# Row sums of the fake-quantised softmax: maximum folded into turned scores, wide exponents, sums by a product with one column of ones

**Trace summary.** How to read it: one execution, slowest core, us unless ns; L and a number is a source line. 1 busy time by engine, 2 the same in 40 slices (tenths; PEclk the granted TensorE clock), 3 DMA queues, 4 the chain that set the end, 5 groups by cost and what they waited for, 6 DMA issues and landing times. The chain is left out here.

```text
span 7874.4 us, 175620 instructions
## 1 busy us (share of the span) xinstructions
PE 6105.8 (78%) x58872; PEld 3938.4 (50%) x58872; DVE 4174.1 (53%) x7888; ACT 3572.5 (45%) x9034; POOL 2375.2 (30%) x3452
## 2 busy tenths in 40 slices
PE   3788878887887989999999882237783227699999
PEld 2555545553333667777777551124452114444454
DVE  4078867776886113443444456767666767611111
ACT  0156644444554114443444338976426986511111
POOL 0067755554554000000000345531245541111110
PEclk9789989997555999999999995559996559899999
DMA  4400001111000541111111123322233322200000
GB/s 140 142 1 0 0 26 44 45 46 30 0 0 18 189 155 36 37 36 40 36 37 37 67 92 107 110 81 71 84 133 107 113 92 71 72 9 9 9 9 12
DMA packets 353752, 461.48 MB, mean 59 GB/s; under 512 B 119680, under 2 KB 229312, under 8 KB 353376
## 3 DMA queue, kind: packets, MB, share of 16 engines
q1 hardware_dynamic: 353632, 459.90, 18.8%
HBM read 264.71 MB, written 195.05 MB: 58 GB/s over the span
## 5 line engine op out<-in xcount | busy, mean ns | idle before, releaser
L2067 ACT ACTIVATE junk<-ps,bias,const 128x128 bf16<-128x128 f32 x2048 | 959.3, 1347 | 6.1 <-DVE bias L2021 6.0
L2067 ACT ACTIVATION_READ_ACCUMULATOR junk<-ps,bias,const 128x1 f32 x2048 | 937.3, 1093 | 0.0
L2096 PE MATMUL ps<-kT,qT 32*128 32x128 bf16 x2048 | 155.4, 302 | 675.9 <-ACT qT L2080 440.0
L2003 POOL TENSOR_SCALAR nat<-nat,const 128x288 f32<-128x288 f32 x384 | 545.1, 1429 | 407.9 <-DMA nat<-qkv_dram 392.3
L2331 PE MATMUL ps<-actT,wu 128*128 128x512 f32 x1152 | 515.9, 600 | 3.4 <-ACT actT L2313 3.4
L2096 PEld LDWEIGHTS ps<-kT,qT 32*128 32x128 bf16 x2048 | 88.2, 125 | 743.1 <-ACT junk L2067 702.7
L2304 ACT ACTIVATE gel<-ps,bu 128x512 f32<-128x512 f32 x144 | 92.0, 684 | 808.1 <-PE ps L2338 808.1
L2018 DVE TENSOR_REDUCE negm<-ps 128x8 f32<-128x1024 f32 x256 | 313.5, 1224 | 254.3 <-PE ps L2096 254.0
L2617 POOL COPY row<-x 128x288 f32 (+1 forms) x128 | 54.8, 429 | 1295.3 <-PE ps L2729 1294.9
L351 POOL TENSOR_TENSOR row<-row,gain 128x288 f32<-128x288 f32 x320 | 254.3, 795 | 526.8 <-DVE row L346 526.8
L2670 ACT ACTIVATE P<-ps 128x2048 f32<-128x2048 f32 x128 | 240.4, 1878 | 352.3 <-PE ps L2713 352.3
(11 more groups left out here) (286 smaller groups left out, 15824.7 us busy)
## 6 DMA issues: line engine op xcount, KB each, us to landing
qkv_dram<-nat SPq DMA_DIRECT2D x128, 432.0 KB, 2.4
nat<-qkv_dram SPq DMA_DIRECT2D x128, 432.0 KB, 3.3
v_dram<-vs SPq DMA_DIRECT2D x96, 512.0 KB, 3.0
q_dram<-hd SPq DMA_DIRECT2D x128, 384.0 KB, 2.4
hd<-q_dram SPq DMA_DIRECT2D x128, 256.0 KB, 2.6
kt_dram<-ks SPq DMA_DIRECT2D x96, 256.0 KB, 2.2
hv<-v_dram SPq DMA_DIRECT2D x128, 136.0 KB
hd<-v_dram SPq DMA_DIRECT2D x64, 256.0 KB, 2.7
```

The source lines that it names most:

```text
L2003: last = g.tensor_scalar(r, r, const[:, 3 + m:4 + m], const[:, 8 + m:9 + m], ALU.mult, ALU.max)
L2067: last = act.activation(junk[:, n, :], ps[:, 2 * h + b_, 128 * c:128 * c + 128], ACT.Exp, bias=bias[:, u, n:n + 1], scale=const[:, 6:7], a ...
L2096: last = pe.matmul(ps[:, j, 128 * c:128 * c + 128], qT[r, u, c, :], kT[r, u, c, :], start=True, stop=True, skip_group_check=True)
```

**Starting point.**

- median of 3 runs: 7885.44 us
- the profiled execution's own time: 7876.14 us
- its span: 7874.4 us
- TensorE (PE), weight loads (PEld): busy 6105.8 us (78%), 3938.4 us (50%)
- VectorE (DVE): busy 4174.1 us (53%)
- ScalarE (ACT): busy 3572.5 us (45%)
- GpSimd (POOL): busy 2375.2 us (30%)
- mean granted TensorE clock: 0.854
- first instruction of the exponents' line (L2067), and last: 4752.7 us, 6463.7 us

**Task.**

```python
def _fake_quant(x, n_bits, always_zero=False):
    levels = float(2 ** n_bits - 1)
    if always_zero:
        delta = jax.lax.stop_gradient(jnp.max(x) / levels)
        zp = jnp.float32(0.0)
    ...
    xq = jnp.clip(_ste_round(x / delta) + zp, 0.0, levels)
    return (xq - zp) * delta

def _quant_attention(x, ctx, Wq, Wk, Wv, Wo, bo):
    ...
    q = _fake_quant(q, NBITS)
    k = _fake_quant(k, NBITS)
    v = _fake_quant(v, NBITS)
    scale = 1.0 / np.sqrt(HD).astype(np.float32)
    scores = jnp.einsum('bhqd,bhkd->bhqk', q, k) * scale
    probs = jax.nn.softmax(scores, axis=-1)
    probs = _fake_quant(probs, SMBITS, always_zero=True)
    out = jnp.einsum('bhqk,bhkd->bhqd', probs, v)
    ...
```

**Change tried.** The pass computes its scores twice. The first set, query rows by keys, is reduced by VectorE to the negated maximum of each row, in one instruction for all 16 heads. GpSimd splits that maximum into three bfloat16 parts and writes them into three spare channels of the query, against which the key has ones. TensorE turns the query with these channels, and ScalarE copies it from PSUM. The second set of scores is computed turned, keys by query rows, with the maximum already subtracted, so that one exponent covers eight heads (128x1024), into a float32 tile. TensorE sums over the keys with one product per head: the exponents are held in TensorE and multiplied with one column of ones. Bias, accumulators and the small copies of sums and maxima go; one of GpSimd's three clips goes to VectorE; both copies of turned queries and keys are ScalarE's. The loop is unrolled by four instead of two, with a look-ahead of four. The core of the diff (the loads and stores on SyncE, which only follow the new look-ahead, are left out):

```diff
-summed = count("summed", 2)
+summed = count("summed")
...
+    def rounds(eng, body):
+
+        def flags(i):
+            return [0 <= i + d < B for d in (4, 3, 2, 1, 0, -1)]
+        for i in range(-4, 4):
+            body(i, i % 4, *flags(i))
+        with eng.Fori(0, (B - 8) // 4) as r:
+            for u in range(4, 8):
+                body(r * 4 + u, u % 4, True, True, True, True, True, True)
+        for i in range(B - 4, B + 1):
+            body(i, i % 4, *flags(i))
+
     with ExitStack() as st:
         nat = sb(st, "nat", [128, 2, 3 * C])
-        hd = sb(st, "hd", [128, 2, 3 * H, HP], BF16)
-        qT = sb(st, "qT", [128, 2, 4, 128], BF16)
-        kT = sb(st, "kT", [128, 2, 4, 128], BF16)
-        negm = sb(st, "negm", [128, 2, 16])
-        bias = sb(st, "bias", [128, 2, 16])
-        rsum = sb(st, "rsum", [128, 2, 16])
-        junk = sb(st, "junk", [128, 16, 128], BF16)
+        hd = sb(st, "hd", [128, 4, 3 * H, HP], BF16)
+        qT = sb(st, "qT", [128, 4, 128], BF16)
+        kT = sb(st, "kT", [128, 4, 4, 128], BF16)
+        mT = sb(st, "mT", [128, 4, 128], BF16)
+        left = sb(st, "left", [128, 4, 4])
+        P = sb(st, "P", [128, 2, 16, 128])
+        ones = sb(st, "ones", [128, 1])
         sums = sb(st, "sums", [128, B, 16])
         negs = sb(st, "negs", [128, B, 16])
+
+        def at(ap, i):
+
+            r = ap[:, i:i + 1, :] if type(i) is int else ap[:, bass.ds(i, 1), :]
+            return r.rearrange("p a (j c) -> p (a j) c", c=4)
 
...
             @block.gpsimd
             def _(g):
+                g.memset(ones[:], 1.0)
                 link(g, g.memset(hd[:], 0.0))
                 link(g, g.memset(hd[:, :, H:2 * H, D:D + 3], 1.0))
 
-                def body(i, u, N, F, S, A, T_):
-                    if F:
-                        g.wait_ge(*qkv_in.after(i + 2))
+                def body(i, z, N4, N, F, S, A, T_):
+                    k, y = i + 1, (z + 1) % 4
+                    if N:
+                        g.wait_ge(*qkv_in.after(i + 3))
                         hold(g)
-                        for m in range(3):
-                            r = nat[:, u, C * m:C * m + C]
+                        for m in range(2):
+                            r = nat[:, (z + 1) % 2, C * m:C * m + C]
                             last = g.tensor_scalar(r, r, const[:, 3 + m:4 + m], const[:, 8 + m:9 + m], ALU.mult, ALU.max)
                         last.then_inc(clip_lo.up(), 1)
-                sweep(g, body)
+                    if S:
+                        col = hd[:, y, 0:H, D:D + 3].rearrange("p (c j) d -> p j c d", j=4)
+                        g.wait_ge(*maxed_all.after(k))
+                        hold(g)
+                        g.wait_ge(*qk_turned.after(k))
+                        hold(g)
+                        g.wait_ge(*qkv_out2.after(k))
+                        hold(g)
+                        g.tensor_copy(col[:, :, :, 0], at(negs, k)).then_inc(part1.up(), 1)
+                        g.wait_ge(*part1.after(k))
+                        hold(g)
+                        g.tensor_tensor(left[:], at(negs, k), col[:, :, :, 0], ALU.subtract).then_inc(part2.up(), 1)
+                        g.wait_ge(*part2.after(k))
+                        hold(g)
+                        g.tensor_copy(col[:, :, :, 1], left[:]).then_inc(part3.up(), 1)
+                        g.wait_ge(*part3.after(k))
+                        g.tensor_tensor(col[:, :, :, 2], left[:], col[:, :, :, 1], ALU.subtract).then_inc(parted.up(), 1)
+                rounds(g, body)
...
-                def maximum(i, u, h):
-                    v.wait_ge(*scores.after(i, h))
-                    if h == 0 and later(i, 2):
-                        v.wait_ge(*sums_kept.after(i - 2))
-                    sc = ps[:, 2 * h:2 * h + 2, :].rearrange("p b (c k) -> p b c k", k=128)
-                    v.tensor_reduce(negm[:, u, 8 * h:8 * h + 8].rearrange("p (b c) -> p b c", c=4), sc, X, ALU.max,
-                                    negate=True).then_inc(maxed.up(), 1)
-                    v.wait_ge(*maxed.after(i, h))
-                    v.tensor_scalar(bias[:, u, 8 * h:8 * h + 8], negm[:, u, 8 * h:8 * h + 8], const[:, 6:7], None,
-                                    ALU.mult).then_inc(bias_up.up(), 1)
-
-                def body(i, u, N, F, S, A, T_):
-                    k, w = i + 1, 1 - u
-                    if A:
-                        maximum(i, u, 0)
+                def body(i, z, N4, N, F, S, A, T_):
+                    k = i + 1
                     if S:
-                        v.wait_ge(*qk_turned.after(k))
-                        if later(k, 2):
-                            v.wait_ge(*scores.after(k - 2))
-                        v.tensor_copy(kT[:, w].rearrange("p c q -> p (c q)"), psb(5)[:, 0:512]).then_inc(k_up2.up(), 1)
-                    if A:
-                        maximum(i, u, 1)
-                    if F:
-                        j = i + 2
+                        v.wait_ge(*scores_all.after(k))
+                        v.tensor_reduce(at(negs, k), ps[:, 0:4, :].rearrange("p j (c k) -> p j c k", c=4), X, ALU.max,
+                                        negate=True).then_inc(maxed_all.up(), 1)
+                    if N:
+                        j = i + 3
+                        v.wait_ge(*qkv_in.after(j))
+                        r = nat[:, (z + 1) % 2, 2 * C:3 * C]
+                        v.tensor_scalar(r, r, const[:, 5:6], const[:, 10:11], ALU.mult, ALU.max).then_inc(clip_v.up(), 1)
                         v.wait_ge(*clip_lo.after(j))
                         for m in range(3):
-                            r = nat[:, u, C * m:C * m + C]
+                            r = nat[:, (z + 1) % 2, C * m:C * m + C]
+                            if m == 2:
+                                v.wait_ge(*clip_v.after(j))
                             last = v.tensor_scalar(r, r, const[:, 11 + m:12 + m], MAGIC, ALU.min, ALU.add)
                         last.then_inc(clip_hi.up(), 1)
                         v.wait_ge(*clip_hi.after(j))
-                        if later(j, 2):
-                            v.wait_ge(*qk_turned.after(j - 2))
-                            v.wait_ge(*qkv_out2.after(j - 2))
-                        v.tensor_scalar(hd[:, u, :, 0:D], nat[:, u, :].rearrange("p (h d) -> p h d", d=D), MAGIC, None,
-                                        ALU.subtract).then_inc(ints.up(), 1)
+                        if later(j, 4):
+                            v.wait_ge(*top_turned.after(j - 4))
+                            v.wait_ge(*qkv_out2.after(j - 4))
+                        v.tensor_scalar(hd[:, (z + 3) % 4, :, 0:D], nat[:, (z + 1) % 2, :].rearrange("p (h d) -> p h d", d=D),
+                                        MAGIC, None, ALU.subtract).then_inc(ints.up(), 1)
                     if T_:
                         v.wait_ge(*summed.after(i - 1))
-                        if type(i) is int:
-                            v.tensor_copy(sums[:, i - 1, :], rsum[:, w, :])
-                            v.tensor_copy(negs[:, i - 1, :], negm[:, w, :]).then_inc(sums_kept.up(), 1)
-                        else:
-                            v.tensor_copy(sums[:, bass.ds(i - 1, 1), :], rsum[:, w:w + 1, :])
-                            v.tensor_copy(negs[:, bass.ds(i - 1, 1), :], negm[:, w:w + 1, :]).then_inc(sums_kept.up(), 1)
-                sweep(v, body)
+                        v.tensor_copy(at(sums, i - 1), ps[:, 7, 256:272].rearrange("p (s c) -> p s c", c=4)
+                                      ).then_inc(sums_kept.up(), 1)
+                rounds(v, body)
...
-                def exps(i, u, h):
-                    act.wait_ge(*bias_up.after(i, h))
+                def exp(i, z, h):
+                    act.wait_ge(*scores_t.after(i, h))
                     if later(i, 2):
-                        act.wait_ge(*sums_kept.after(i - 2))
-                    for b_ in range(2):
-                        for c in range(4):
-                            n = 8 * h + 4 * b_ + c
-                            last = act.activation(junk[:, n, :], ps[:, 2 * h + b_, 128 * c:128 * c + 128], ACT.Exp,
-                                                  bias=bias[:, u, n:n + 1], scale=const[:, 6:7],
-                                                  accum_out=rsum[:, u, n:n + 1])
-                    last.then_inc(summed.up(), 1)
-
-                def body(i, u, N, F, S, A, T_):
+                        act.wait_ge(*summed.after(i - 2))
+                    act.activation(P[:, z % 2, 8 * h:8 * h + 8, :].rearrange("p n q -> p (n q)"),
+                                   ps[:, 4:6, :].rearrange("p b q -> p (b q)"), ACT.Exp,
+                                   scale=const[:, 6:7]).then_inc(probs.up(), 1)
+
+                def body(i, z, N4, N, F, S, A, T_):
+                    f = i + 2
                     if A:
-                        exps(i, u, 0)
-                    if S:
```

(115 more changed lines are left out.)

**Estimate beforehand.** It took VectorE or TensorE to bound the row-sum pass after ScalarE, at 5.7 us a slice instead of 7.5; 128 slices times 1.8 us saved 230 us, giving 7655 us, range 7560 to 7930.

**Outcome.** Slower: a run takes 3.8% more time than it did.

The kernel became slower: 8184.28 us as the median of four runs (8179.62 to 8192.92) against 7884.24 us, a ratio of 1.0381 with a 95% interval of 1.0368 to 1.0394. The profiled execution has a span of 8177.8 us, against 7874.4 us before.

The account below looks back on a forecast made before the run.

Parts of the forecast that it names:

- sixteen narrow exponents per slice: In the row-sum pass, sixteen 128x128 exponents were said to fill nearly all of ScalarE's 7.5 us a slice.
- ScalarE would fall to about 3.8 us: Per slice of the row-sum pass: two 128x1024 exponents at 1.12 us each and three copies near half a microsecond.
- the limit would pass to VectorE or TensorE: In the row-sum pass, one of these two engines would set the slice's pace after ScalarE's 7.5 us.
- VectorE's part: VectorE's work per row-sum slice, with the maximum and an added clip: about 5 us, 5.5 with waits.
- The rest of TensorE: TensorE's work per row-sum slice apart from the sixteen products: about 2.2 us.
- The step that failed: In the row-sum pass, a never-idle TensorE should get the full clock, though one-column products may not earn it.
- the likeliest time: The whole kernel at 7655 us, from 5.7 us a row-sum slice instead of 7.5.
- The term that was too small besides: Weight loads of the sixteen float32 products per row-sum slice: 32 at 0.08 us, 2.6 us in all.
- the bound: From float32 transposes less their latency: some 0.12 us a record at most at full clock.
- The way to a slower end: In the row-sum pass, clock stays at 0.50, products cost 6 us, slice 8.4 us, kernel 8000 us; slower had chance 0.21.
- My own bound of 7 to 10 us: TensorE's whole work per row-sum slice at half clock, against near 5 us at full clock.

**Why the prediction was wrong.**

The main cause: the sixteen products a slice that each hold a 128x128 float32 tile of exponents in TensorE and multiply it with one column cost 6.90 us a slice, at a granted clock of 0.50. TensorE, which had been busy for 137.28 us of 488 in this pass, now set its pace at 9.83 us a slice where ScalarE had set it at 7.5. With the same products in bfloat16 the kernel took 7557 us, and with only one product a slice 7557 us as well, against 8184 us changed and 7884 us before.

- That sixteen narrow exponents per slice set ScalarE's pace, and that ScalarE would fall to about 3.8 us, was right: it was busy for 233.94 us in 64 slices, 3.7 us each.
- That the limit would pass to VectorE or TensorE was right in that it passed to TensorE. VectorE's part I had too high: 5 us, or 5.5 with its waits, where it was busy for 264.03 us in 64 slices, 4.1 us each. With the products out of the way it would not have been VectorE either: a slice took 4.9 us, and by the trace GpSimd set that, with 4.1 us of work (I had about 4.5) and 0.8 us between its own instructions.
- The rest of TensorE I had at 2.2 us at full clock; at half clock it took 2.9 us, so this term was not too small.
- The step that failed is the sentence that a TensorE that never idles should be granted the full clock; the likeliest time rested on it, since it took TensorE's slice at full clock, near 5 us. TensorE was busy for 200.00 of 200 us and the clock stayed at 0.50. With 64 columns of ones in place of one it still did; with 128, which leave TensorE busy for only 175.88 of 200 us, it rose to 1.00 in some 20 us, and the kernel took 7739 us, some 140 us less than before the change. So with float32 products the clock decided between a gain and a loss. In these runs the profile's busy time and the granted clock did not go together. The profile of the kernel before had a hint that I did not weigh: between 2000 and 2400 us TensorE was busy for 336.11 of 400 us at a granted clock of 0.50, and between 3000 and 3300 us for 300.00 of 300 us at 1.00. "TensorE: Matmul & The Clock Gate" of the Trainium skill, Part 1 on the clock gate, says that the clock is set by how busy TensorE has been of late. If busy is read as the profile's busy time, this trace does not agree: 200.00 of 200 us at 0.50.
- The term that was too small besides is the load, at 0.08 us a record and 2.6 us a slice at full clock (the trace has two records for each float32 product). It is at most 0.114 us a record and 3.65 us a slice at the full clock (measured with 128 columns, whose streaming it may include) and 0.216 us and 6.90 us at half. I had read it off float32 transposes, which gave some 0.12 us a record at most at the full clock, and then gone below that bound with no row to show for it; the bound was the better estimate.
- The price by type is now measured: 0.216 us a record, two records a product, for float32, and 0.031 us, one record, for bfloat16, at the same half clock. The Trainium skill's "TensorE: Matmul & The Clock Gate", section on weight-path perf modes, says that the fast weight load is used for 128 weights of a type other than float32. The trace agrees in kind, with 0.216 us against 0.031 us in two runs that differ in nothing but the type.
- The way to a slower end that I had named was the right one, a clock that stays at 0.50, but its time was too short: I had 6 us for the products and 8000 us; they took 6.90 us, the slice 9.83 us instead of 8.4, the kernel 8184 us. My own bound of 7 to 10 us for TensorE's slice at half clock held the measured 9.83; the 8.4 us was near its middle, and the upper end of the range, 7930 us, lay even below the 8000 us that this way gave.

What stays open: whether one-column float32 products would have kept a full clock, had the pass begun with it, was not tried; nor why 128 columns raised the clock and 64 did not. That the 0.216 us are the load of the tile is argued, from 64 columns taking about as long as one, and no run changed the size of the tile; in another pass of the changed kernel (3000 to 3300 us, clock 1.00) a float32 load of 128x32 lasts 0.110 us and one of 128x128 0.190 us, which fits. That GpSimd sets the 4.9 us that remain in bfloat16 is read from the trace and was not tried by a run.

**What to carry to other kernels.**

A product with one moving column took here as long as its stationary operand's load, so price the load, by type and number of records, at the clock of that stretch: sixteen float32 tiles of 128x128 cost 6.90 us at half clock and the same in bfloat16 0.50 us. Look at the granted clock of the stretch and not at TensorE's busy share to judge whether it will run at full speed: 100% busy went with the half clock, 88% with the full one. Where work moves to a TensorE that was mostly idle, its clock may be half of what other passes show, and a price read there nearly doubles: 0.216 us a load here against 0.114 us.

**What the runs showed of the hardware that I had not expected.**

- More work was faster: 128 columns of ones instead of one took the kernel from 8184 to 7739 us, since the granted clock went from 0.50 to 1.00, while 64 columns left it at 0.50 and took 8199 us.
- What streams was hidden behind the float32 loads: at a clock of 0.50, 64 columns took 7.09 us for 32 records and one column 6.99 us.
- In bfloat16, 128x128 loads with one column each follow one another every 0.031 us at the half clock, so the sixteen sums a slice over 128 keys for 128 queries are nearly free: 0.58 us, hidden in TensorE's wait for an exponent of 1.11 us.
